# Gated cross-attention and expert MLP: Silu table and silus ahead of the routed inputs, high-part products first, z norms of second groups on GpSimd

**Profile.** The page is one execution under the profiler, slowest core; times in us unless marked ns, Lnnn a source line. Parts: engine busy times, 40 slices in busy tenths (PEclk is TensorE's granted clock), DMA queues, the critical chain, the costliest instruction groups (busy, mean ns, idle before and its releaser), DMA issues. The chain is left out here.

```text
span 331.0 us, 7726 instructions
## 1 busy us (share of the span) xinstructions
PE 284.1 (86%) x1999; PEld 250.3 (76%) x1999; DVE 241.9 (73%) x873; ACT 227.8 (69%) x548; POOL 192.7 (58%) x288
## 2 busy tenths in 40 slices
PE   0787797989988989979889869899999999979970
PEld 0576587978978978869779758787788988868860
DVE  3519569689698798796767985889777877757850
ACT  3377798787986996987988777656566666646610
POOL 3242142286585683883883736747677775576773
PEclk9999999999999999999999999999999999999997
DMA  7997022044052063021020216754545444254310
GB/s 147 255 334 185 4 62 64 0 116 138 3 152 101 2 188 95 1 88 43 34 82 18 104 50 198 206 189 130 139 128 141 136 130 132 76 145 132 96 43 6
DMA packets 37449, 35.52 MB, mean 107 GB/s; under 512 B 4870, under 2 KB 33801, under 8 KB 37408
## 3 DMA queue, kind: packets, MB, share of 16 engines
q1 hardware_dynamic: 31776, 22.38, 26.3%
q0 software_dynamic: 5344, 12.66, 10.9%
q10 hardware_dynamic: 288, 0.00, 0.0%
HBM read 21.18 MB, written 14.30 MB: 107 GB/s over the span
## 5 line engine op out<-in xcount | busy, mean ns | idle before, releaser
L442 POOL DMA_INDIRECT out<-gate_up,srow x71 | 73.4, 1033 | 35.4 <-issue 32.1
L403 POOL DMA_INDIRECT sorted_rows<-rows,pos x64 | 63.5, 992 | 24.6 <-issue 18.0
L380 POOL TENSOR_SCALAR n<-x_sb,root,x_bias 128x128 f32<-128x128 f32 x60 | 26.3, 452 | 55.6 <-DVE x_bias L730 55.6
L664 ACT ACTIVATE xf_hi<-bank,lnb,lnw 128x256 fp32r<-128x256 f32 (+1 forms) x36 | 20.3, 563 | 41.6 <-PE bank L1356 41.5
L1406 PE MATMUL bank<-down,probsT 128*128 x284 | 38.2, 277 | 1.4 <-DVE gate_up L1129 1.4
L676 ACT ACTIVATE act_s<-bank,srow 128x256 f32<-128x256 f32 x71 | 33.6, 474 | 5.1 <-PE bank L1379 4.6
L1406 PEld LDWEIGHTS bank<-down,probsT 128*128 128x128 f32 x284 | 34.6, 192 | 2.8 <-issue 2.8
L1242 PE MATMUL bank<-xf_hi,gate_up_lo 128*128 128x512 f32 x64 | 28.0, 437 | 9.5 <-DVE hid_s L828 7.5
L1113 DVE SCALAR_TENSOR_TENSOR n1T<-bank,srow,act_s 128x256 f32<-128x256 f32 x71 | 33.8, 483 | 2.8 <-ACT act_s L676 2.4
L391 POOL TENSOR_SCALAR rows<-x,base_scale,base_bias 128x128 f32<-128x128 f32 x56 | 25.0, 458 | 16.9 <-DVE base_bias L812 16.7
L1379 PE MATMUL bank<-gate_up_lo,xf_hi 128*128 x71 | 31.2, 440 | 1.8 <-DVE xf_lo L1104 0.9
(11 more groups left out here) (145 smaller groups left out, 697.5 us busy)
## 6 DMA issues: line engine op xcount, KB each, us to landing
srow<-sorted_rows SPq DMA_DIRECT2D x71, 129.0 KB, 2.1
x_sb<-in_x SPq DMA_DIRECT2D x16, 256.0 KB, 3.7
ctx_sb<-in_ctx SPq DMA_DIRECT2D x16, 240.0 KB, 4.4
sorted_rows<-filling SPq DMA_DIRECT2D x9, 129.0 KB
out<-gate_up,srow POOLq DMA_INDIRECT x71, 2.4
gate_up<-in_L_ffn_gate_w SPq DMA_DIRECT2D x1, 1024.0 KB, 7.6
gate_up<-in_L_ffn_up_w SPq DMA_DIRECT2D x1, 1024.0 KB, 10.1
sorted_rows<-rows,pos POOLq DMA_INDIRECT x64, 2.9
```

The costliest lines, as they stand in the source:

```text
L380: last = pool.tensor_scalar(n1[:, h, j, :], x_sb[:, g % X_RING, j, :], root[:, q % 2, t:t + 1], x_bias[:, q % 2, t:t + 1], ALU.mult, ALU.add)
L403: pool.indirect_dma_start(out=scratch, out_offset=bass.IndirectOffsetOnAxis(ap=pos[:, p % 2, t:t + 1], axis=0), in_=rows[:, GROUP * slot + ...
L442: pool.indirect_dma_start(out=out_rows, out_offset=bass.IndirectOffsetOnAxis(ap=srow_i[:, slot, i, TOKEN:TOKEN + 1], axis=0), in_=res[:, n ...
```

**Starting point.**

| | before |
|---|---|
| device time, median of 3 (range) | 336.81 us (336.62 to 338.1) |
| the profiled execution: its time / its span | 332.75 us / 331.0 us |
| TensorE (PE) busy | 284.1 us, 86% |
| VectorE (DVE) busy | 241.9 us, 73% |
| ScalarE (ACT) busy | 227.8 us, 69% |
| GpSimd (POOL) busy | 192.7 us, 58% |
| routed scatter to `out`, GpSimd, 71 of them | busy 73.4 us, idle before them 35.4 us |

**Computes.**

```python
x = x + tanh(g_xattn) * (softmax(LN(x) @ ctx.T / sqrt(128)) @ ctx @ W_out.T + b_out)    # 64 x 128 tokens of 128, 120 context rows each
xf = LN(x) * w + b
top_idx, top_score = argmax(xf @ router), sigmoid(max(xf @ router))               # one of 8 experts for each token
xe = xf * top_score
routed = (silu(xe @ gate[e]) * (xe @ up[e])) @ down[e]                            # e = top_idx, 128 -> 256 -> 128
shared = (silu(xf @ sh_gate) * (xf @ sh_up)) @ sh_down
x = x + tanh(g_ffn) * (routed + shared)
```

**Modification.**

- **Pipeline, ScalarE.** The Silu table is loaded at the start of the iteration, before the z norm of the pair's first group. The two shared silus of the late group come right after that norm, ahead of the copies of `xf` and of both context copies. The z norm of the second group leaves ScalarE; GpSimd does it ahead of its `x_norm` calls.
- **Pipeline, TensorE.** Both shared gate/up chunks of the late group stand ahead of its logits and of the z transposes. In chunk 0 all four products with `xf_hi` come first and wait only for `xf_hi`; the two with `xf_lo` follow. Logits wait for their own group alone.
- **Pipeline, VectorE.** The hidden products of the late group come ahead of `xf_rest`; part of the statistics of `x` moves behind the first hidden product, and the two score maxima behind `places`.
- **Where the halves meet.** Another order on all three engines, one more table load each way on ScalarE (Ln/Exp for `roots`, then Silu), `xf_rest2(0)` ahead of the last `places`, and on GpSimd the z norm of the last group between scatters of groups `GROUPS-5` and `GROUPS-4`.
- **Expert tiles.** The products are ordered `hi*lo weights`, `hi*hi`, `lo*hi`, and only the third waits for `xf_lo`, in the first tile of each pair.

```diff
+            def z_norm(g):
+                at, q = GROUP * (g % ROW_RING), g // 2
+                pool.wait_ge(s_zb, g + 1)
+                if g >= ROW_RING:
+                    pool.wait_ge(sent[g % ROW_RING], 16 * GROUP * (g // ROW_RING))
+                for j in range(GROUP):
+                    last = pool.tensor_scalar(rows[:, at + j, 0:H], x1[:, g % X1_RING, j, :], root[:, q % 2, PT + j:PT + j + 1],
+                                              z_bias[:, 1, j:j + 1], ALU.mult, ALU.add)
+                last.then_inc(s_z[1], 1)
+
...
                     pool.drain()
+                if pair_live(routed):
+                    z_norm(2 * routed + 1)
                 if pair_live(c):
...
                     next_tokens(2 * done + 1)
-            for g in range(GROUPS - 6, GROUPS):
+            for g in range(GROUPS - 6, GROUPS - 4):
+                scatter(g)
+            z_norm(GROUPS - 1)
+            for g in range(GROUPS - 4, GROUPS):
                 scatter(g)
...
                     act.wait_ge(s_lg, 2 * (g // 2 - 1))
-                act.activation(xf_hi[:, h, :], zd_bank(g)[:, :], ACT.Identity, bias=lnb[:, :], scale=lnw[:, :])
+                act.activation(xf_hi[:, h, :], zd_bank(g)[:, :], ACT.Identity, bias=lnb[:, :], scale=lnw[:, :]).then_inc(s_xf_hi, 1)
                 act.activation(xfT[:, g % 4, :], zd_bank(g)[:, :], ACT.Identity, bias=lnb[:, :], scale=lnw[:, :]).then_inc(s_xfT, 1)
...
             def z_norm(g):
-                at, h = GROUP * (g % ROW_RING), g % 2
-                z_scale = z_root if h == 0 else root[:, g // 2 % 2, PT:PT + GROUP]
+                at = GROUP * (g % ROW_RING)
                 act.wait_ge(s_zb, g + 1)
...
                     last = act.activation(rows[:, at + j, 0:H], x1[:, g % X1_RING, j, :], ACT.Identity,
-                                          bias=z_bias[:, h, j:j + 1], scale=z_scale[:, j:j + 1])
-                last.then_inc(s_z, 1)
+                                          bias=z_bias[:, 0, j:j + 1], scale=z_root[:, j:j + 1])
+                last.then_inc(s_z[0], 1)
...
                     copy_context(b)
+                    copy_xf(0)
+                if pair_live(routed):
+                    act.preload_act_table_set("silu_and_others")
                 if pair_live(late):
                     z_norm(2 * routed)
-                    copy_context(a)
-                if pair_live(routed):
-                    copy_xf(2 * routed)
-                    act.preload_act_table_set("silu_and_others")
-                if pair_live(late):
                     shared_silu(2 * late + 1, 0, attn)
                     shared_silu(2 * late + 1, 1, attn)
+                    copy_xf(2 * routed)
+                    copy_context(a)
                     copy_context(b)
...
                     weights_hi(E)
-                if pair_live(routed):
-                    z_norm(2 * routed + 1)
                 copy_probs(b)
...
             final = PAIRS - 1
+            act.preload_act_table_set("silu_and_others")
             z_norm(2 * final)
+            shared_silu(2 * final - 1, 0, PAIRS)
+            shared_silu(2 * final - 1, 1, PAIRS)
             copy_xf(2 * final)
+            act.preload_act_table_set("natural_log_exp_and_others")
             roots(PAIRS + 1)
             act.preload_act_table_set("silu_and_others")
-            shared_silu(2 * final - 1, 0, PAIRS)
-            shared_silu(2 * final - 1, 1, PAIRS)
             score_tanh(final - 1)
-            z_norm(2 * final + 1)
             shared_silu(2 * final, 0, PAIRS)
+            shared_silu(2 * final, 1, PAIRS)
+            final_residual_and_z(2 * final)
             copy_xf(2 * final + 1)
-            final_residual_and_z(2 * final)
-            shared_silu(2 * final, 1, PAIRS)
             final_residual_and_z(2 * final + 1)
+            shared_silu(2 * final + 1, 0, PAIRS)
             score_tanh(final)
...
                 cols = slice(0, P * tiles_of(n))
-                act.activation(xf_hi[:, h, cols], b_zT2[:, cols], ACT.Identity, bias=lnb[:, :], scale=lnw[:, :])
+                act.activation(xf_hi[:, h, cols], b_zT2[:, cols], ACT.Identity, bias=lnb[:, :],
+                               scale=lnw[:, :]).then_inc(t_xf_hi, 1)
                 act.activation(xfT[:, h, cols], b_zT2[:, cols], ACT.Identity, bias=lnb[:, :],
...
-            shared_silu(2 * final + 1, 0, PAIRS)
             affine(0)
...
                 if c >= 4:
-                    dve.wait_ge(s_z, 2 * (c - 4) + 2)
+                    dve.wait_ge(s_z[1], c - 3)
                 dve.scalar_tensor_tensor(root[:, c % 2, cols], root_err[:, cols], 1.5, root0[:, cols], ALU.add, ALU.mult).then_inc(s_root, 1)
...
                 if g >= X1_RING:
-                    dve.wait_ge(s_z, g - X1_RING + 1)
+                    dve.wait_ge(s_z[h], (g - X1_RING) // 2 + 1)
                     dve.wait_ge(s_base0, g - X1_RING + 1)
...
                 if q >= 1:
-                    dve.wait_ge(s_z, 2 * q - 1)
+                    dve.wait_ge(s_z[0], q)
                 dve.scalar_tensor_tensor(z_root[:, :], z_err[:, :], 1.5, z_root0[:, :], ALU.add, ALU.mult).then_inc(s_zroot, 1)
...
                     if g >= 2:
-                        dve.wait_ge(s_z, g - 1)
+                        dve.wait_ge(s_z[1], q)
                 z_scale = z_root if h == 0 else root[:, q % 2, PT:PT + GROUP]
...
                     x_stats(2 * c)
-                    x_stats(2 * c + 1)
-                    x_moments(2 * c)
-                    x_moments(2 * c + 1)
-                    x_square(c)
+                if pair_live(late):
+                    shared_hidden(2 * late + 1, 0, attn)
+                    shared_hidden(2 * late + 1, 1, attn)
                 if pair_live(routed):
...
                 if pair_live(late):
-                    shared_hidden(2 * late + 1, 0, attn)
-                    shared_hidden(2 * late + 1, 1, attn)
                     top_logit(late)
...
                     shared_hidden(2 * routed, 0, attn)
-                score_max(a)
-                score_max(b)
+                if pair_live(c):
+                    x_stats(2 * c + 1)
+                    x_moments(2 * c)
+                    x_moments(2 * c + 1)
+                    x_square(c)
                 if pair_live(late):
...
                     next_free(late)
+                score_max(a)
+                score_max(b)
                 if pair_live(routed):
...
             final = PAIRS - 1
+            shared_hidden(2 * final - 1, 0, PAIRS)
+            shared_hidden(2 * final - 1, 1, PAIRS)
+            tiles_passed(0)
+            xf_rest(2 * final)
             top_logit(final - 1)
...
             new_roots(PAIRS + 1)
-            xf_rest(2 * final)
+            tiles_placed(0)
             places(final - 1)
             next_free(final - 1)
-            shared_hidden(2 * final - 1, 0, PAIRS)
             position(final - 1)
-            shared_hidden(2 * final - 1, 1, PAIRS)
             row_numbers(final - 1)
-            tiles_passed(0)
-            tiles_placed(0)
             shared_hidden(2 * final, 0, PAIRS)
+            shared_hidden(2 * final, 1, PAIRS)
             base(2 * final - 1)
+            xf_rest(2 * final + 1)
             tiles_experts(0)
-            xf_rest(2 * final + 1)
-            shared_hidden(2 * final, 1, PAIRS)
+            base(2 * final)
+            shared_hidden(2 * final + 1, 0, PAIRS)
             top_logit(final)
...
             choose(final)
-            base(2 * final)
-            places(final)
-            next_free(final)
-            position(final)
-            row_numbers(final)
-            dve.wait_ge(s_free, PAIRS + 1)
-            dve.tensor_copy(fill_row[:, :], first_free[:, :]).then_inc(s_fill_row, 1)
             def xf_rest2(n):
...
+            xf_rest2(0)
+            places(final)
+            next_free(final)
+            position(final)
+            row_numbers(final)
+            dve.wait_ge(s_free, PAIRS + 1)
+            dve.tensor_copy(fill_row[:, :], first_free[:, :]).then_inc(s_fill_row, 1)
             def routed_hidden(n):
...
-            shared_hidden(2 * final + 1, 0, PAIRS)
-            xf_rest2(0)
             shared_hidden(2 * final + 1, 1, PAIRS)
...
                 h, at = g % 2, GROUP * (g % ROW_RING)
-                pe.wait_ge(s_z, g + 1)
+                pe.wait_ge(s_z[h], g // 2 + 1)
                 if g == GROUPS - 1:
...
                     pe.wait_ge(s_gu_lo, 1)
-                pe.wait_ge(s_xf_lo, g + 1)
+                pe.wait_ge(s_xf_hi, g + 1)
                 if k >= 2:
...
                 gate_bank, up_bank = chunk_banks(g, m, attn)
-                for bank, at, signal in ((gate_bank, m * P, s_gate), (up_bank, I + m * P, s_gus)):
-                    for i, (xf, w) in enumerate(((xf_hi, gate_up_lo), (xf_hi, gate_up_hi), (xf_lo, gate_up_hi))):
-                        last = pe.matmul(bank[:, :], w[:, E, at:at + P], xf[:, h, :], start=(i == 0), stop=(i == 2))
```

(48 more changed lines are left out.)

**Predicted.** No single bound in the pipelined half: TensorE busy 18.84 of 20 us, the rest hand-overs. Sum: 336.8 - 6.6 (iterations) - 2 (halves' meeting) + 1 (given back) - 0.5 (tiles) = 328.7 us, range 322.5 to 335.5.

**Outcome.** New time over old: 0.9666, so faster.

The changed kernel takes 323.94 us (median of 4, 323.16 to 324.5) against 336.72 us before (median of 4, 336.36 to 338.1), a ratio of 0.9666 with a 95% interval of 0.9614 to 0.9717. The profiled spans, 331.0 and 322.6 us, lie only 8.4 us apart. The profiled execution before took 332.75 us, 4 us less than the median, at a granted TensorE clock of 0.993 on average; the 22 executions of that kernel timed beside the experiments had 0.968 to 0.993, half of them under 0.98, and the changed kernel's four had 0.978 to 0.984. So about 4 of the 12.8 us are not in the two profiles.

A forecast was written before the change was run, and what follows sets the result against it.

The forecast's parts named there:

- 1.1 us for each of six iterations: Pipelined half: each of six full iterations gets 1.1 us shorter, 6.6 us in all.
- the forecast had 6.6: Pipelined half: the total gain forecast, 1.1 us off each of six full iterations.
- single hand-overs: Pipeline iteration: TensorE's 0.77 us wait for the hidden product, and about 0.7 us of low-part subtraction on VectorE.
- The table load of 1.28 us leaves the path to the silu: Pipeline, ScalarE: the 1.28 us load leaves the step from gate product to silu, which ended in a 0.77 us TensorE wait.
- The norm on GpSimd fits in its idle time: Pipeline: GpSimd takes ScalarE's 1.69 us norm into an idle stretch of 5.32 us per iteration.
- the way to slower that the forecast feared: Pipeline: GpSimd's norms of x up to 1.8 us late, scatters and tiles late: about 340 us; slower given 0.08.
- 2 us gained where the halves meet, 1 us given back: Halves' meeting: removing most of TensorE's 2.75 us idle gains 2 us; extra table load and GpSimd's last norm cost 1 us.
- The expert tiles "should only start earlier": Expert tiles: they keep TensorE near full and should only start earlier, with at most 0.5 us from the low part.
- The 0.5 us for the later wait for the low part in the tiles: Expert tiles: waiting later for the low part takes at most 0.5 us off.
- The forecast's 8.1 us: Whole kernel: the summed gain, from 336.8 to 328.7 us.

**Why the prediction was right, and where its sum missed.**

The forecast was 328.7 us with a range of 322.5 to 335.5; the kernel takes 323.94 us, down from 336.72. The direction held, and so did the mechanism as far as it went: hand-overs that TensorE waited for in each iteration are gone. The terms of the sum were off by several microseconds each, in both directions.

**The main cause.** Two parts of the change together: silus and their table ahead of the copies (with the matching order on TensorE and VectorE), and gate/up products that start on the high part. With only these two put into the kernel before, an iteration takes 21.26 us, where the kernel before takes 23.03 and the changed one 21.15, and the kernel takes 326.95 us. Neither part pays without the other. The changed kernel with the old iteration order took 342.31 us, and with the old order of products 339.17 us; the kernel before took 336.77 us beside them.

**Why they need each other.** Silus ahead mean that `xf` is copied later, so its low part is late. Products that wait for it then stand still for 1.21 us in one piece. A start on the high part with the silus still late brings TensorE to the z transposes sooner, where it waits up to 1.48 us in one piece instead of 0.9. Even at full clock each part alone gains little: 0.2 to 0.4 us in an iteration for the start on the high part with the old order, and 0.7 us for the new order with the old products (22.32 against 23.03 us, with the wait filled as told next), where both together gain 1.9 us.

**Why neither gains alone.** Behind such waits the granted clock often fell from 1.00 to 0.50 (from 2.4 to 1.2 GHz) for 3 to 7 us. With the old order of products it fell in five iterations in a row. With four useless products of 0.9 us put into that wait, the clock stayed at 1.00, the step fell from 23.79 to 22.32 us and the time from 339.17 to 331.52 us. So more than half of the price of that wait, 1.47 of 23.79 - 21.15 = 2.64 us per iteration, was the clock behind it. With the old iteration order it fell in three of six iterations: the same wait of 1.48 us was followed by nearly 7 us at 0.50 in an iteration of 25.0 us and by none in the next one, of 22.8 us. What decides between the two is not shown. The length of the wait alone doesn't: in its profiled execution the kernel before waited 2.75 us in one piece up to 194.22 us and stayed at 1.00, and a wait of 1.94 us near 40 us was followed by a fall in the changed kernel and by none in the same kernel with only the old order where the halves meet.

The Trainium skill, "TensorE: Matmul & The Clock Gate", section "What's actually happening", says that the clock of TensorE is gated by how busy it has been recently, with full rate and half rate as the two states seen. These traces agree: 1.00 and 0.50 are the levels, and work put into the gap was enough to keep it at full rate.

**1.1 us for each of six iterations: mis-sized.** This is the step that failed. Five iterations went from 23.06 to 21.07 us on average, 2.0 us each; the last routing product of six came 10.5 us earlier where the forecast had 6.6. The forecast followed single hand-overs (0.77 us behind the table load, the subtraction for the low part) and discounted them, although it had read that TensorE idled 1.2 to 2 us in an iteration. Nearly all of that idle time went: TensorE was busy for 19.78 of 20 us between 120 and 140 us, after 18.84. The waits for rows of first groups, 0.9 us at most, were not in its list, and the new order moved the gate chunks ahead of them.

**The table load of 1.28 us leaves the path to the silu: right.** It now stands from 112.65 us, ahead of the norm. The Trainium skill, "ScalarE: Activation LUTs", section "What ACT_TABLE_LOAD costs", has 1283 ns for the load; the traces show 1.28 us. The section adds a drain of about 1380 ns for each switch of sets, which this trace doesn't show: the activation ahead ends 0.01 us before the load starts, and the next one starts 0.02 us after it ends. What moving the load is worth alone was not measured.

**The norm on GpSimd fits in its idle time: right, and of no worth by itself.** GpSimd waited 0.64 us where it had waited 5.32, and TensorE's waits for its late norms of x came to 0.5 us in all between 60 and 175 us, so the way to slower that the forecast feared did not open. With the norms put back on ScalarE the kernel took 323.99 us, the same.

**2 us gained where the halves meet, 1 us given back: a net of 1.8 us in the profiles, but none in the time.** From the last routing product of the pipeline to the first expert tile it took 31.0 us before and 29.2 us after, and the idle of 2.75 us is gone. With only that order put back it was 32.2 us, with about 1.5 us of it lost to a low clock, the first scatter to `out` came 0.8 us later by the same mark, and yet the kernel took 324.34 us, the same as with it. TensorE's earlier start is lost again in the tiles: by that mark the last scatter came 1.5 us later in the changed kernel. Norm and meeting order both left out cost about 3 us (326.95); how they cover for one another was not traced further.

**The expert tiles "should only start earlier": wrong by some microseconds.** In the profiles the first tile started 12.3 us earlier and the last scatter 8.4 us earlier. GpSimd may scatter results only after all its 64 scatters of rows, and its first one came 10.2 us earlier. A slot for rows is free when its result is stored, so TensorE, being earlier, waited 2.12 us for rows at 220.64 us. The stretch from 220 to 240 us then ran at a mean clock of 0.91, where it had been 1.00 before; 0.09 of 20 us is 1.8 us, as an estimate. These two nearly account for the 3.9 us. The 0.5 us for the later wait for the low part in the tiles wasn't measured by itself.

**How near the sum came, and by what luck.** In the two profiles 10.5 us in the pipeline and 1.8 us where the halves meet, less 3.9 us in the tiles, make the 8.4 us between the spans. The forecast's 8.1 us is close to that because too little for the iterations and nothing for the loss in the tiles cancel. The medians lie 12.8 us apart. The other 4 us come from the kernel before, whose usual executions are longer than the profiled one, with a lower mean clock; where in them the time goes was not traced.

**What to carry to other kernels.**

Sum up all the idle time of the limiting engine in one period of the pipeline, and ask of each piece whether the new order leaves it in place; that gives the size better than the hand-overs that the change names. Parts of a reordering can be worth less than nothing one by one and a gain together, so a part tested alone that loses isn't thereby refuted. On TensorE look at the longest wait as well as the sum: here waits of 1.1 to 1.5 us in one piece were in most iterations, though not in all, followed by a half clock, and work of no use in the gap was cheaper than the gap. And a sum that starts from a median but takes its terms from one profile should say how far the two lie apart.

**What the runs showed that was not expected.**

- One wait of 1.21 us in an otherwise full iteration was followed by 4 us at a mean clock of 0.57, and one of 1.48 us by more than 5 us at 0.50, but the next wait of 1.48 us in the same execution by none. The fall came up to 2 us after TensorE had resumed work (idle until 95.10 us, full clock up to 97 us).
- TensorE work without any use made a kernel faster: 331.52 us with 28 more matmuls against 339.17 us without them, timed apart, and 22.32 against 23.79 us for one iteration.
- Executions of the unchanged kernel differ, and their mean granted clock with them: spans of 331.1 and 330.4 us at 0.992 and 0.993, of 335.1 and 337.6 us at 0.981 and 0.968. The mean clock isn't the whole of it: spans of 334.5 and 341.5 us had 0.969 and 0.971. A single profile of such a kernel can look 4 us better than its median.
